# GpSimd's product of a scan unit as two instructions of 512 columns, with a scatter between them

### Which function is being tuned?

```python
x = u @ Win + b_in
x = silu(depthwise_conv3_same(x, convw, convb))
dt = softplus(x @ Wdt + bdt);  Bm = x @ Wb + bb;  Cm = x @ Wc + bc
dA = exp(dt[..., None] * A)                       # A: 128 x 16
dBx = dt[..., None] * Bm[:, :, None, :] * x[..., None]
h = dA_t * h + dBx_t                              # scan over t
y_t = einsum('bdn,bn->bd', h, C_t)                # sum over the 16 state indices n
x1 = layernorm(u + (y * silu(u @ Wg + bg)) @ Wout + bout)
# FFN: top 2 of 8 experts by x1 @ Wgate.T, silu(x1 W1) * (x1 W2), W3, weighted sum
out = layernorm(x1 + ffn(x1))
```

### Which lines change?

The product is issued as two instructions of 512 columns, each with a semaphore of its own. In a unit with scatters the first of them is issued after the first half; the second, where there is one, after the second half. TensorE waits for each half ahead of that half's matmul; the waits of the scan and of the load of C are for the second half.

```diff
-        prod_ready, y_added = sem("prod_ready"), sem("y_added")
+        half_ready, y_added = [sem("half_ready0"), sem("half_ready1")], sem("y_added")
...
                 if not isinstance(g, int) or g >= C_RING:
-                    wait(sp, prod_ready, g - C_RING + 1)
+                    wait(sp, half_ready[1], g - C_RING + 1)
...
-                    nc.gpsimd.tensor_tensor(prod[:, n % RING, :], state[:, n % RING, :], c_all[:, n % C_RING, :],
-                                            ALU.mult).then_inc(prod_ready, 1)
-                    if b >= LATE:
-                        for k in SCATTERS_AT[n]:
-                            scatter(b - LATE, 1 - par, k // 2, (k % 2,))
+                    for h, s in enumerate(HALVES):
+                        nc.gpsimd.tensor_tensor(prod[:, n % RING, s], state[:, n % RING, s], c_all[:, n % C_RING, s],
+                                                ALU.mult).then_inc(half_ready[h], 1)
+                        if b >= LATE:
+                            for k in SCATTERS_AT[n][h:h + 1]:
+                                scatter(b - LATE, 1 - par, k // 2, (k % 2,))
...
             def add_state(b, n):
-                wait(pe, prod_ready, b * N + n + 1)
                 for h, s in enumerate(HALVES):
+                    wait(pe, half_ready[h], b * N + n + 1)
...
                 if not isinstance(g, int) or g >= RING:
-                    wait(dve, prod_ready, g - RING + 1)
+                    wait(dve, half_ready[1], g - RING + 1)
```

### What did one profiled run look like?

The page is one execution under the profiler, slowest core; times in us unless marked ns, Lnnn a source line. Parts: engine busy times, 40 slices in busy tenths (PEclk is TensorE's granted clock), DMA queues, the critical chain, the costliest instruction groups (busy, mean ns, idle before and its releaser), DMA issues.

```text
span 1092.1 us, 14953 instructions
## 1 busy us (share of the span) xinstructions
PE 838.7 (77%) x3701; PEld 532.8 (49%) x3702; DVE 878.8 (80%) x1506; ACT 494.2 (45%) x909; POOL 629.8 (58%) x464
## 2 busy tenths in 40 slices
PE   5798798688678796997948967999999879999000
PEld 1233343243233242433413446898989779898000
DVE  1889999899999999999999966676767557676843
ACT  4553463353552734633622333444544434444844
POOL 3366556457688687787758877760000017773673
PEclk8588989889899789887888787999999989999555
DMA  1764344344353453553524313321212533332233
GB/s 31 250 216 153 114 144 154 110 150 136 128 171 130 133 177 119 146 174 108 174 104 150 115 47 96 106 66 55 60 58 59 161 95 111 111 111 74 82 89 103
DMA packets 108904, 130.25 MB, mean 119 GB/s; under 512 B 13349, under 2 KB 84613, under 8 KB 108869
## 3 DMA queue, kind: packets, MB, share of 16 engines
q1 hardware_dynamic: 78468, 102.47, 29.8%
q0 software_dynamic: 8704, 17.84, 5.2%
q10 hardware_dynamic: 21696, 9.55, 3.0%
HBM read 102.02 MB, written 27.79 MB: 119 GB/s over the span
## 4 chain that ended last, share of the span: by engine, by line
PE 31%; DVE 8%; issue 6%; POOL 5%; DMA 2%; ACT 1%; SPq 0%; POOLq 0%; DVEq 0%; ACTq 0%
PE ps_b L757 5%; PE ps_s L789 5%; PE ps_b L781 4%; PE ps_b L759 4%; PE ps_b L758 4%; PE ps_s L791 4%; POOL raw L560 2%; PE ps_y L612 2%; POOL y_got L560 2%; DVE state L1097 2%; PE ps_s L765 1%; DMA x_slot<-x_sorted 1%; DVE ps_b L1088 1%; PE ps_b L624 1%; PE ps_b L718 0%
## 5 line engine op out<-in xcount | busy, mean ns | idle before, releaser
L499 POOL TENSOR_TENSOR prod<-state,c_all 128x1024 f32<-128x1024 f32 x128 | 331.0, 2586 | 188.0 <-DVE state L1097 182.1
L1097 DVE TENSOR_TENSOR_SCAN state<-decay,ps_b 128x1024 f32<-128x1024 f32 x128 | 292.0, 2281 | 20.3 <-issue 17.9
L612 PE MATMUL ps_y<-prod,ident 128*128 128x512 f32 x512 | 292.1, 699 | 4.3 <-DVE yz L1105 4.3
L560 POOL DMA_INDIRECT y_got<-y_sorted,y_place x64 | 61.6, 962 | 202.5 <-DVE y_slot L1350 165.9
L872 ACT ACTIVATE decay<-dt,a_dn 128x1024 f32<-128x1024 f32 x128 | 141.6, 1141 | 61.9 <-DVE state L1097 60.4
L1088 DVE TENSOR_TENSOR ps_b<-dtx,ps_b 128x1024 f32<-128x1024 f32 x128 | 156.1, 1220 | 5.2 <-PE ps_b L624 4.9
L612 PEld LDWEIGHTS ps_y<-prod,ident 128*128 128x128 f32 x512 | 96.2, 208 | 127.1 <-issue 124.1
L624 PE MATMUL ps_b<-bc_split,pick 64*128 64x512 f32 x256 | 103.9, 489 | 66.6 <-DVE state L1097 61.9
L471 POOL DMA_INDIRECT x_sorted<-x_row,place x128 | 131.3, 1026 | 29.1 <-issue 28.6
L978 ACT ACTIVATE act<-ps_b 128x341 f32<-128x341 f32 x144 | 65.7, 456 | 174.3 <-PE ps_b L759 173.3
L757 PE MATMUL ps_b<-w_hi,x_hi 128*128 x288 | 114.7, 398 | 23.7 <-issue 22.1
(11 more groups left out here) (165 smaller groups left out, 1263.8 us busy)
## 6 DMA issues: line engine op xcount, KB each, us to landing
c_all<-c_rows SPq DMA_DIRECT2D x128, 512.0 KB, 3.7
x_slot<-x_sorted SPq DMA_DIRECT2D x144, 64.0 KB
y_sorted<-y_slot ACTq DMA_DIRECT2D x144, 64.0 KB
u_in<-in_L_attn_u_dram SPq DMA_DIRECT2D x8, 512.0 KB, 5.4
u_res<-in_L_attn_u_dram SPq DMA_DIRECT2D x8, 512.0 KB, 5.6
x_rows<-x_row SPq DMA_DIRECT2D x8, 512.0 KB, 5.2
out_dram<-x SPq DMA_DIRECT2D x8, 512.0 KB, 3.3
x_sorted<-x_row,place POOLq DMA_INDIRECT x128, 3.6
```

What stands on the lines that cost most here:

```text
L499: nc.gpsimd.tensor_tensor(prod[:, n % RING, :], state[:, n % RING, :], c_all[:, n % C_RING, :], ALU.mult).then_inc(prod_ready, 1)
L560: nc.gpsimd.indirect_dma_start(y_got[k][:, j, :], None, done, bass.IndirectOffsetOnAxis(y_place[:, k, j:j + 1], 0)).then_inc(y_gathered[b] ...
L612: ins = nc.tensor.matmul(ps_y[:, s], ident[:], prod[:, n % RING, s], start=n == 0, stop=n == N - 1)
L1097: nc.vector.tensor_tensor_scan(state[:, n % RING, :], decay[:, n % RING, :], ps_b[n % 2][:], 0.0, ALU.mult, ALU.add).then_inc(state_ready, 1)
```

### What were the times without the change?

| what | value |
| --- | --- |
| time, median of 3 runs | 1092.84 us (1091.54 to 1095.02) |
| the profiled execution's own time | 1093.94 us |
| its span in the profile | 1092.1 us |
| VectorE busy over the span | 878.8 us (80%) |
| GpSimd busy over the span | 629.8 us (58%) |
| VectorE / GpSimd busy in the 65 us from 105 to 170 | 60.37 / 39.87 us |
| VectorE / GpSimd busy in the 65 us from 365 to 430 | 64.70 / 51.94 us |
| product L499, 128 times | mean 2586 ns |
| scan L1097, 128 times | mean 2281 ns |
| multiply L1088, 128 times | mean 1220 ns |

### What happened to the run time?

Slower: a run takes 1.8% more time than it did.

The changed kernel takes 1112.89 us (median of 4 runs, 1111.66 to 1114.91) against 1092.62 us before (4 runs): a ratio of 1.0184, 95% interval 1.016 to 1.0209. It is slower by some 20 us. The profiled execution took 1113.92 us, its span is 1111.7 us at a mean granted clock of 0.87 (0.868 before).

A forecast was written before the change was run, and what follows sets the result against it. VectorE was taken to bound the scan part. From 1092.8 us, 8.4 us of shorter waits came off and about 4 us of new waits were added, giving 1088.4 us; predicted 1088.5 us, range 1081.5 to 1097.

The forecast's parts named there:

- VectorE bounds the part: Scan part: VectorE is busy nearly throughout and sets the time, while GpSimd has slack; no size given.
- TensorE gains nothing from an early first half: Scan part: TensorE adds a product four units later, so getting its first half early is worth nothing.
- the convolution's first step waits for the product: Start of the product, seven of eight rows: half the length cuts VectorE's wait by about 1.2 us each, 8.4 us.
- VectorE is let in between two halves that stand back to back: Between the product's halves on GpSimd: VectorE gets SBUF there, the condition for the 8.4 us gain.
- the way to a slower kernel: Back-to-back halves: VectorE not let in, gain only 4.8 us; rows 3 to 7 lose some 10; about 1098 us; slower 0.19.
- the term for the second half behind the scatter: Rows with scatters: VectorE's steps wait for the rest of a half, 0.1 us for ten units of five rows, about 4 us.

### Why was the prediction wrong?

The main cause of the outcome: with the scatter between the halves, the second half of the product is still reading and writing SBUF when VectorE, the engine that bounds the scan part, comes out of its scan and issues a step on SBUF operands. That step waits until GpSimd lets go. VectorE's busy time rose by 22.8 us, the kernel by some 20 us. With the same two halves back to back and the scatters behind them, GpSimd was as busy (648.0 against 650.4 us) and the kernel took 1080.4 us: 32 us less, and 1% faster than the undivided product. With the scatters behind both halves in units 0, 1, 9 and 10 alone it took 1091.75 us, as before the change.

- That VectorE bounds the part and that TensorE gains nothing from an early first half: right as far as the traces show. VectorE's extra busy time is about the size of the loss, and VectorE waits idle for no product. With the scatters behind both halves, VectorE's 12.1 us less explain all but about 1 us of the 13.3 us gained, so little can be left for TensorE's earlier start.
- That the convolution's first step waits for the product and would wait 1.2 us less per time: right in kind and nearly in size (2.95 to 1.86 us, 1.1 us). But the median of its eight durations was taken for seven of them; only five had waited (rows 2 to 6), so that this step gave 5.5 us, not 8.4. A second step of this kind, a routing step of 8 columns that took 2.4 us in six runs, was overlooked; it gave 6.6 us more. The gain side was about 12 us, larger than the 8.4 forecast.
- That VectorE is let in between two halves that stand back to back: right for these two steps, in rows without scatters too (1.87 us at 189.31 and 1.27 us at 217.48 in row 2). So the way to a slower kernel that assumed no gain there had this part wrong. It is no rule for every step: many of the steps that lost waited for two halves in a row.
- The step that failed is the term for the second half behind the scatter: "0.1 us for ten units of five rows", about 4 us. The mechanism was named, that this half ends just when VectorE's steps begin and makes them wait for its rest, but each collision was priced at 0.1 us, the estimate for a second start on GpSimd (0.14 us measured), and not at the rest of a half. Measured, the six worst steps lost 12.2 + 10.3 + 4.2 + 3.4 + 3.4 + 2.2 = 35.7 us. The double scatter of unit 9 puts GpSimd about 2 us behind the scan at unit 10, before and after; before, the next step still found it free, but with one half a scatter later it did not. The steps lost 1.1 us each where they met one half in full, and 1.4 to 2.9 us where they waited across two in a row (`rank<-rank,offset`, an addition of 64 columns, from 469.18 to 471.80, the halves from 469.18 to 471.70). That VectorE can lose two of GpSimd's instructions in a row was in neither the sum nor the scenario for a slower kernel.
- The prediction's scenario for a slower kernel had this cost at some 10 us and 1098 us at the end: the right side, with little over a quarter of the 35.7 us.

The kernel before had a fit that shows in none of its waits: at unit 10 of row 5 its product ended at 459.66 and the next two-operand step began at 459.81. A change that moves the product's end by a microsecond has to be held against the start of every such step, not against the mean length of a unit.

The Trainium skill, "SBUF — State Buffer", section "Who interferes with whom", states that a VectorE instruction with two SBUF inputs contends with a GpSimd instruction that reads SBUF; its section "Summary: rules for kernel authors" states that the second one to issue fully blocks until the first finishes. The trace agrees that such steps wait: the multiply with one input in PSUM stays within 1205 to 1230 ns in all its 128 executions in the changed kernel, though 126 of them overlap a product, while the two-input step of 64 columns goes from 0.20 to 2.8 us. Two steps with one tensor of input, the convolution's first step and a copy of 16 columns, waited too, 1.1 us each. As to order and length the trace agrees in part: a step that asked during one half also waited for the next in several places, and twice in the last row a step of 64 columns came while GpSimd was still in a scatter and yet waited for both halves behind it (2.77 us at 604.01, the half from 604.19; 3.09 us at 632.45, the half from 632.92).

### What carries over to other kernels?

Where GpSimd and the engine that bounds the kernel exclude each other on SBUF, place GpSimd's long SBUF instruction where that engine works from PSUM, and let descriptor work such as a scatter fill the time when its SBUF steps come: beside a scatter a two-operand step ran at its usual 1.22 us here (460.05 in the kernel before). The scatter may pay for it: it took 1.68 instead of 1.01 us at 455.58, beside another such step. Splitting GpSimd's instruction shortened the waits at the start of a product to a half, but here it paid only with the halves kept together and the scatters behind them. A step whose duration has a median far above its minimum, at the same shape, was a hidden wait here; list all of them, with their counts, before pricing a change.

### What did the runs show of the hardware?

- A second start on GpSimd is cheap: a pair of halves back to back took 2.50 us, the undisturbed whole product 2.36 us, so about 0.14 us.
- Between two halves that stand back to back VectorE was let in at some places and not at others. With the scatters behind both halves its convolution step waited 1.1 us for the first half, and the second took 1.71 instead of 1.27 us, since VectorE went first. In the changed kernel a step of 0.20 us took 1.63 us at 417.25 and 2.62 us at 469.18: it wasn't let in between the two halves. It is not a matter of one unit's halves against two units': the routing step `part<-top,rank` came 0.29 us ahead of the end of unit 12's second half in four rows, and took 1.60 and 1.62 us in two of them (318.97, 560.29), 0.38 us in the other two (400.26, 480.24); and with the scatters behind both halves a step of 8 columns at 548.36 took 2.52 us, across both halves of one unit. What decides is open; no run isolated it.
- The hold works the other way too: a scatter that takes 1.01 us took 1.81 us at 438.84 in the changed kernel, where the convolution's last step (437.44, 2.33 us, whose wait ended at about the end of the half, 438.68) was running. The product pays too: in the kernel before it took 3.44 instead of 2.36 us at 423.40, just behind the convolution's second step, which began at 423.35 and took its usual 1.28 us.
- With the product left whole but issued behind the scatter, about 1.2 us later, two steps of VectorE gained 19.6 us and three others lost 15.1 us: 1089.4 us, 0.3% faster than before, hardly more than the noise (interval of the ratio 0.9943 to 0.9993). The same displacement helps one step and hurts the next.
